# An attention and expert-layer kernel: probabilities times values issued for two key tiles at a time, embedding steps in pairs

## The chip, the cores and the metric

One core of a Trainium2 chip runs the whole program. The metric is the device time of one execution in microseconds (us); lower is better.

## The reference

Eight images `x` (64 channels, 128 time steps, 64 variables each) become tokens, 32 text tokens are put behind them, and one attention layer and one layer of experts follow:

```python
def reference(x, txt, ...):
    h = _L0_tok_ref(x, L0_tok_W)              # patches of 16, rfft, linear map to 64: 1024 tokens
    h = jnp.concatenate([h, txt], axis=1)     # 8 x 1056 x 64
    h = h + _L0_attn_ref(_layernorm(h), ...)  # 4 heads of 16
    h = h + _L0_ffn_ref(_layernorm(h), ...)   # 8 experts, the top 2 weighted
    return h

def _L0_attn_ref(x, w_qkv, w_proj, b_proj):
    ...
    attn = jnp.einsum('bhnd,bhmd->bhnm', q, k) * SCALE
    attn = jax.nn.softmax(attn, axis=-1)
    out = jnp.einsum('bhnm,bhmd->bhnd', attn, v)
    ...
    return out @ w_proj.T + b_proj
```

## The kernel before, in words

The program has a start (set-up and the first pair of images), an attention stage of eight **slots**, one per image, and an expert stage. All engines walk through the same units and steps (`run_phase1`), each issuing its own part.

A slot has 99 **units** in three **chunks** of queries (384, 384 and 288 of the 1056), 33 units each. The first unit of a chunk scores the 32 text keys for all four heads (L1181), each of the other 32 one key tile of 128 and one head (L1185). ScalarE turns each into probabilities (L920, L927). Three banks take the scores in turn, so the score of unit u waits for the exponential of unit u - 3. Four units, one key tile with its four heads, make a **group**; a slot has 24 groups, and their probabilities go round in three buffers.

`heads_times_v` multiplies a group's probabilities with the values (**PV**, L1163, fp32: eight matmuls, two passes for each of four heads, the heads in four column strips of 32) and adds to one bank for the chunk; after the chunk's eighth group L1168 adds the text keys and ScalarE empties the bank at the seventh unit of the next chunk (L912). `weigh_unit` says at which unit a group is issued; `PV_LAG` is the distance to the unit at which the group's chunk or tile begins.

Between the units every engine takes **side steps** (`side_steps`, with tables `AT_...` of units), and the steps of the row maxima (`max_steps`, spread over the units by `MAX_PLACE`). Within a unit the order is: score, steps of the maxima, PV, side steps.

- *Maxima.* For the next chunk of queries, TensorE makes scores in one of three banks (L1222, 512 keys at a time; L1228 and L1233 for the text keys and text queries), and VectorE reduces each (L1035, L1038, L1043). The matmul for maximum n waits for the reduction of maximum n - 3. In units 0 to 67 four of five units have one, later about every second. After a chunk's last maximum VectorE makes the negated maximum in three bf16 parts (L1049 to L1065), and the step `shift` (L1244) turns them on TensorE, at units 26, 52 and 90; VectorE copies the result (L1074) and three DMAs write it into the query stack, which the next chunk's first score waits for.
- *Embedding.* In slots 0, 2 and 4 the next pair of images is made into tokens: for each of two halves eight steps (`embed`, L1199) of four matmuls 128 x 64 by 128 x 512 (fp32: two images, two passes each) add up in the one bank of the side steps. The units are in `AT_EMBED`; the last step of a half is part of the first two steps of `AT_TOKENISE`.
- *Others.* Values of the next image (L1280, L1284) at units 0 and 3, output projection of the image before (`finish`, L1300) at units 27, 30 and 33, query and key projection (L1276) at units 36, 39 and 42 in odd slots and 92, 94 and 97 in even ones. Slot 6 has no projection; in slot 7 there are no maxima for a next image, and the layer norm of the expert stage begins (L457, L508).

Of the kernel before, what the change touches and what calls it, by code (L numbers as in the profile page):

```python
# [21 lines left out]
H, DH = 4, 16  # L22
# [6 lines left out]
KT = IMG // P  # L29
# [8 lines left out]
UNITS = NCH * UPC  # L38
GROUPS = NCH * KT
# [19 lines left out]
AT_FINISH = [27, 30, 33]  # L59
AT_SPREAD = [0, 2, 2]  # L60
AT_STACK = [1, 3]
AT_EMBED = [list(range(34, 49, 2)), list(range(50, 65, 2))]
AT_VARY = [74, 75, 76]
AT_ROOT = [77, 78, 79, 80]
AT_TOKENISE = [AT_EMBED[0][-1], AT_EMBED[1][-1], 66, 68, 70, 72, AT_VARY[-1], 86, 88, 90]
# [46 lines left out]
    return found  # L112


PV_LAG = 2 * H

N_SETUP = 13
SHIFT_DMAS = TPC
# [7 lines left out]
def build(nc, x, txt, tok_w, w_qkv, w_proj, b_proj, gate_w, gate_b, w1, b1, w2, b2, consts, out):  # L126
    with ExitStack() as ctx:
# [169 lines left out]
        def side_steps(u, stages, b, par, q, g):  # L297

            ahead = q + 1 if par else q + 2
            order = []  # L300
            for i in range(3):
                if "finish" in stages and u == AT_SPREAD[i]:
                    order.append(("spread", i, b - 1, 1 - par, q, g))
            for i in range(2):
                if "following" in stages and u == AT_STACK[i] + (AT_FIRST["project"][-1] if "first" in stages else 0):
                    order.append(("stack", i, b + 1, 1 - par, q + 1, g))
            if u == AT_RECIP and "finish" in stages:
                order.append(("recip", 0, b - 1, 1 - par, q, g))
            if "load" in stages and u in AT_LOAD["load"]:
                order.append(("load", AT_LOAD["load"].index(u), None, None, q + 2, g))  # L310
            if "first" in stages and u in AT_LOAD["first"]:
                order.append(("load", X_EARLY + AT_LOAD["first"].index(u), None, None, 1, g))
            if "first" in stages and u == AT_FFN:
                order.append(("ffn", 0, None, None, None, g))
            for name, stage, at, t, tpar, pair in (
                    ("first", "project", AT_FIRST["project"], b + 1, 1 - par, q + 1),
                    ("first", "values", AT_FIRST["values"], b + 1, 1 - par, q + 1),
                    ("values", "values", AT_VALUES, b + 1, 1 - par, q + 1),
                    ("finish", "finish", AT_FINISH, b - 1, 1 - par, q),
                    ("tokenise", "tokenise", AT_TOKENISE, None, None, q + 2),  # L320
                    ("project", "project", AT_PROJECT["odd" if par else "even"], b + 2, par, ahead)):
                if name in stages:
                    if stage == "finish" and u in AT_NORMALISE:
                        order.append(("normalise", AT_NORMALISE.index(u), t, tpar, pair, g))
                    if stage == "tokenise" and u in AT_VARY[:-1]:
                        order.append(("vary", AT_VARY.index(u), None, None, pair, g))
                    if u in at:
                        order.append((stage, at.index(u), t, tpar, pair, g))
                    if stage == "tokenise":
                        for i in range(2):  # L330
                            if u in AT_EMBED[i][:-1]:
                                order.append(("embed", (i, AT_EMBED[i].index(u)), None, None, pair, g))
                        if u in AT_ROOT:
                            order.append(("root", 1 + AT_ROOT.index(u), None, None, pair, g))
                    g = g + USES[stage]
            return order
# [399 lines left out]
        with nc.Block() as block:  # L736
# [396 lines left out]
            def _(pe):  # L1133
# [18 lines left out]
                def heads_times_v(b, par, group, g):  # L1152

                    qc, kt = divmod(group, KT)
                    n = QW[qc]
                    pe.wait_ge(exp_done, UNITS * b + UPC * qc + 1 + H * kt + H)
                    if kt == 0:
                        at_least(pe, o_free, NCH * b + qc)
                        if qc == 0:

                            pe.wait_ge(side_free, g)
                    for h in range(H):
                        last = nc.tensor.matmul(o_bank[32 * h:32 * h + 32, 0:n], v_tiles[par][:, kt, h, :],  # L1163
                                                probs[:, group % 3, h, 0:n], start=(kt == 0), stop=False,
                                                skip_group_check=True)
                    last.then_inc(pv_done, 1)
                    if kt == KT - 1:
                        nc.tensor.matmul(o_bank[:, 0:n], v_tail[par][:, :], probs_tail[qc][:, 0:n], start=False, stop=True,  # L1168
                                         skip_group_check=True).then_inc(o_ready, 1)
# [18 lines left out]

                def weigh_unit(b, par, u, g):
                    chunk_of, step = divmod(u - PV_LAG, UPC)  # L1190
                    if chunk_of >= 0 and step % H == 0 and step < H * KT:
                        heads_times_v(b, par, KT * chunk_of + step // H, g)

                def embed(bank, half, part):

# [209 lines left out]
```

## Time and profile before

| | us |
|---|---|
| median of 2 runs (887.7 and 892.65) | 890.17 |
| the profiled execution's own time | 891.45 |
| its span, first to last instruction | 889.6 |
| TensorE matmuls busy | 801.3 |
| VectorE busy | 557.6 |
| ScalarE busy | 462.9 |
| GpSimd busy | 131.8 |

The span lies inside the execution's time; what is left (1.85 us) is around it. Busy times of engines overlap. PE is TensorE's matmuls, PEld its weight loads, DVE VectorE, ACT ScalarE, POOL GpSimd, SP SyncE. The attention stage's slots start at about 95, 199, 264, 354, 419, 508, 573 and 635 us, and the expert stage follows at 705.

### The profile page before, as it was taken

How to read it: one execution, taken by the hardware profiler on the slowest of the kernel's cores; microseconds unless marked ns; L12 is line 12 of the kernel's file. 1: busy time of each engine (PE TensorE's matmuls, PEld its weight loads, DVE VectorE, ACT ScalarE, POOL GpSimd, SP SyncE). 2: the span in 40 equal slices, each digit the busy share in tenths (PEclk: the TensorE clock that was granted, in tenths of full speed). 3: DMA queues.
4: the chain of work that ended last, by engine and by line, in shares of the span. 5: the costliest groups of instructions: out<-in, count | busy, mean ns of one | idle time of the engine just before them, and what ended most of it. 6: DMA issues, size and time to landing. Idle time of an engine off the chain costs nothing.

```text
span 889.6 us, 14564 instructions
## 1 busy us (share of the span) xinstructions
PE 801.3 (90%) x5448; PEld 314.8 (35%) x5448; DVE 557.6 (63%) x1193; ACT 462.9 (52%) x1061; POOL 131.8 (15%) x148
## 2 busy tenths in 40 slices
PE   1946899999999999999999999999998899999995
PEld 1331332333342234334223423433334354545442
DVE  5036564558879457887944788788883266565632
ACT  0110254536666454666645466657764745464662
POOL 0010100011101001110100111010010045354564
PEclk9955589969999999999999999999999999999998
DMA  9339260106556100655510060150000554646471
GB/s 186 73 48 171 56 76 7 31 2 96 109 95 80 50 1 2 103 106 96 75 49 1 8 83 2 23 84 32 10 8 1 98 116 90 134 98 126 96 153 24
DMA packets 61933, 60.05 MB, mean 67 GB/s; under 512 B 23839, under 2 KB 54055, under 8 KB 61863
## 3 DMA queue, kind: packets, MB, share of 16 engines
q1 hardware_dynamic: 59264, 57.58, 36.5%
q10 hardware_dynamic: 2599, 1.54, 1.3%
q8 instruction: 43, 0.70, 0.4%
q14 instruction: 27, 0.22, 0.1%
HBM read 38.88 MB, written 2.57 MB: 47 GB/s over the span
## 4 chain that ended last, share of the span: by engine, by line
PE 74%; DVE 14%; ACT 4%; DMA 3%; issue 3%; POOL 0%; ACTq 0%; SPq 0%; POOLq 0%
PE bank L1163 14%; PE bank L1185 13%; PE bank L1222 10%; PE bank L1199 7%; PE bank L1331 6%; PE bank L1314 6%; DVE max_parts L1035 4%; PE bank L1276 2%; PE bank L1168 2%; ACT probs L927 2%; PE bank L457 2%; PE bank L1300 2%; PE bank L508 2%; PE bank L1280 2%; DMA k_stack<-part 1%
## 5 line engine op out<-in xcount | busy, mean ns | idle before, releaser
L1035 DVE TENSOR_REDUCE max_parts<-bank 128x1 f32<-128x512 f32 x512 | 331.1, 684 | 140.3 <-PE bank L1222 138.2
L927 ACT ACTIVATE probs<-bank 128x384 f32<-128x384 f32 (+1 forms) x768 | 312.4, 465 | 189.8 <-PE bank L1185 188.5
L1185 PE MATMUL bank<-q_stack,k_stack 99*128 99x384 bf16 (+1 forms) x768 | 227.3, 323 | 5.4 <-ACT probs L927 5.1
L1222 PE MATMUL bank<-k_stack,q_stack 96*128 96x512 bf16 x512 | 205.0, 403 | 13.6 <-DMA k_stack<-part 10.7
L1163 PE MATMUL bank<-probs,v_tiles 128*32 128x384 f32 (+1 forms) x1536 | 158.1, 485 | 2.2 <-ACT heads_out L912 2.1
L1185 PEld LDWEIGHTS bank<-q_stack,k_stack 99*128 99x128 bf16 x768 | 72.7, 99 | 200.6 <-ACT probs L927 151.4
L975 ACT ACTIVATE hid<-bank,biases 128x704 f32<-128x704 f32 x96 | 77.6, 844 | 58.4 <-PE bank L1331 58.1
L1123 DVE SCALAR_TENSOR_TENSOR prod<-bank,biases,cwb 128x352 f32<-128x352 f32 x96 | 55.3, 579 | 66.0 <-PE bank L1314 58.7
L876 POOL TENSOR_TENSOR acc<-acc,prod 128x352 f32<-128x352 f32 x84 | 78.3, 932 | 61.4 <-DVE prod L1123 57.4
L856 POOL TENSOR_TENSOR part<-qk_rest,part 128x352 bf16<-128x352 f32 x24 | 20.4, 852 | 372.8 <-DVE part L1083 372.8
L1222 PEld LDWEIGHTS bank<-k_stack,q_stack 96*128 96x128 bf16 x512 | 50.7, 99 | 57.5 <-DVE max_parts L1035 24.0
L1199 PE MATMUL bank<-x,tok_m 128*64 128x512 f32 x256 | 68.9, 637 | 1.7 <-DVE tok_m L1017 1.1
L1314 PE MATMUL bank<-hid,w_sb 128*64 128x352 f32 x384 | 67.8, 472 | 1.5 <-DVE prod L1123 1.5
L862 POOL TENSOR_TENSOR on<-heads_out,recip 128x352 f32<-128x352 f32 x24 | 21.9, 936 | 237.2 <-DMA recip<-recip_rows 237.2
L1163 PEld LDWEIGHTS bank<-probs,v_tiles 128*32 128x32 f32 x1536 | 30.9, 109 | 62.6 <-ACT probs L927 41.6
L1331 PE MATMUL bank<-xn_odd,w_sb 64*128 64x352 f32 x192 | 36.2, 495 | 0.6 <-ACT hid L975 0.6
L1331 PE MATMUL bank<-xn,w_sb 64*128 64x352 f32 x192 | 35.2, 483 | 0.6 <-ACT hid L975 0.6
L1314 PEld LDWEIGHTS bank<-hid,w_sb 128*64 128x64 f32 x384 | 23.2, 136 | 34.4 <-issue 28.4
L920 ACT ACTIVATE probs_tail<-bank 128x384 f32<-128x384 f32 (+1 forms) x24 | 11.1, 463 | 43.1 <-PE bank L1181 43.1
L508 PE MATMUL bank<-ident_half,root_part 128*64 128x128 bf16 (+1 forms) x432 | 18.1, 231 | 12.6 <-DVE root_part L498 8.7
L936 ACT ACTIVATE part<-bank 128x352 bf16<-128x352 f32 x24 | 11.1, 464 | 31.4 <-PE bank L1276 31.1
L1276 PE MATMUL bank<-xn,qkT 64*128 64x352 f32 x48 | 24.1, 594 | 1.0 <-DVE xn L1096 0.6
(146 smaller groups left out, 585.8 us busy)
## 6 DMA issues: line engine op xcount, KB each, us to landing
cwb<-gates_by_expert SPq DMA_DIRECT2D x24, 704.0 KB, 11.1
x<-in_x SPq DMA_DIRECT2D x48, 256.0 KB, 7.0
q_stack<-part SPq DMA_DIRECT2D x48, 132.0 KB, 4.6
k_stack<-part SPq DMA_DIRECT2D x42, 132.0 KB, 5.1
x<-in_x SPq DMA_DIRECT2D x4, 576.0 KB, 12.5
h_res<-h_new SPq DMA_DIRECT2D x4, 528.0 KB, 3.0
recip<-recip_rows SPq DMA_DIRECT2D x32, 66.0 KB, 2.5
h_all<-h_res SPq DMA_DIRECT2D x4, 528.0 KB, 4.0
```

The costliest lines, as they stand in the source:

```text
L876: nc.gpsimd.tensor_tensor(dst, h2_all[:, p, chunk[c]] if e == 0 else dst, prod[:, n % N_PROD, :], ALU.add).then_inc(summed, 1)
L927: nc.scalar.activation(probs[:, group % 3, h, 0:n], src, ACT.Exp, scale=SCALE).then_inc(exp_done, 1)
L975: nc.scalar.activation(hid[:, n % N_HID, :, :], psum[:, first:first + 2, 0:CH], ACT.Gelu, bias=b1_sb[:, e:e + 1]).then_inc(gelu_done, 1)
L1035: nc.vector.tensor_reduce(max_parts[:, c, H * j + h, i % 2:i % 2 + 1], src[:, :], AX.X, ALU.max)\
L1123: nc.vector.scalar_tensor_tensor(out=prod[:, n % N_PROD, :], in0=banks[4 + n % 2][:, 0:CH], scalar=b2_sb[:, e:e + 1], in1=cwb[p % 2][:, e, ...
L1163: last = nc.tensor.matmul(o_bank[32 * h:32 * h + 32, 0:n], v_tiles[par][:, kt, h, :], probs[:, group % 3, h, 0:n], start=(kt == 0), stop=F ...
L1185: last = nc.tensor.matmul(bank[:, 0:n], ks[par][0:ROWS + 3, h, P * kt:P * kt + P], qs[par][0:ROWS + 3, h, QC[qc]], start=True, stop=True)
L1199: last = nc.tensor.matmul(bank[D * bp:D * bp + D, :], tok_m[:, part, :], xt[bp][:, first:first + NPATCH // 2, t4, :], start=(part == 0), s ...
L1222: last = nc.tensor.matmul(bank[:, :], queries(h, j), ks[par][0:ROWS, h, HALF * (i % 2):HALF * (i % 2) + HALF], start=True, stop=True)
L1276: last = nc.tensor.matmul(bank[:, 0:CH], qkT[rows, :], xn[rows, chunk[i]], start=True, stop=True)
L1314: last = nc.tensor.matmul(banks[4 + n % 2][D * bp:D * bp + D, 0:CH], w2_sb[:, m % E, :], hid[:, n % N_HID, bp, :], start=True, stop=True)
L1331: last = nc.tensor.matmul(banks[2 * (n % 2) + bp][:, 0:CH], w1_sb[rows, e, :], xn2[p % 2][rows, chunk[c]], start=True, stop=True)
```

## The change

`PV_LAG` grows from 8 units to 11. PV is issued at every eighth unit of the 33, and then for two groups one after the other; the last but one group of the slot gets a line of its own at unit 98, where it stood before, and the last one still follows after the units. The embedding steps of a half are issued two at a time, at four units instead of eight, so the step that completes a half is at units 47 and 63 instead of 48 and 64. The loop over the embedding steps moves ahead of the other token steps in a unit, and lets a unit appear twice. Five lines are added in all, so the lines behind have other numbers: after, PV is L1165, its text part L1170, scores are L1183 and L1187, embedding is L1204, maxima are L1227 to L1238, the shift is L1249.

```diff
-AT_EMBED = [list(range(34, 49, 2)), list(range(50, 65, 2))]
+AT_EMBED = [[34, 34, 38, 38, 41, 41, 47, 47], [50, 50, 55, 55, 58, 58, 63, 63]]
...
-PV_LAG = 2 * H
+PV_LAG = 2 * H + 3
...
+                    if stage == "tokenise":
+                        for i in range(2):
+                            for part, at_part in enumerate(AT_EMBED[i][:-1]):
+                                if u == at_part:
+                                    order.append(("embed", (i, part), None, None, pair, g))
                     if stage == "tokenise" and u in AT_VARY[:-1]:
                         order.append(("vary", AT_VARY.index(u), None, None, pair, g))
                     if u in at:
                         order.append((stage, at.index(u), t, tpar, pair, g))
                     if stage == "tokenise":
-                        for i in range(2):
-                            if u in AT_EMBED[i][:-1]:
-                                order.append(("embed", (i, AT_EMBED[i].index(u)), None, None, pair, g))
                         if u in AT_ROOT:
...
                     chunk_of, step = divmod(u - PV_LAG, UPC)
-                    if chunk_of >= 0 and step % H == 0 and step < H * KT:
+                    if chunk_of >= 0 and step % (2 * H) == 0 and step < H * KT:
                         heads_times_v(b, par, KT * chunk_of + step // H, g)
+                        heads_times_v(b, par, KT * chunk_of + step // H + 1, g)
+                    if u == UNITS - 1:
+                        heads_times_v(b, par, GROUPS - 2, g)
```

On TensorE, units 20 to 26 of a slot, from the PV of unit 20 to the shift, read before (`x4` are the four heads, `k_stack,q_stack` are maxima, `q_stack,k_stack` scores, 36x128 is the shift):

```order
L1163 MATMUL bank<-probs,v_tiles 32x384 x4
L1185 MATMUL bank<-q_stack,k_stack 128x384
L1222 MATMUL bank<-k_stack,q_stack 128x512
L1185 MATMUL bank<-q_stack,k_stack 128x384
L1228 MATMUL bank<-k_stack,q_stack 128x32 x12
L1185 MATMUL bank<-q_stack,k_stack 128x384
L1222 MATMUL bank<-k_stack,q_stack 128x512
L1185 MATMUL bank<-q_stack,k_stack 128x384
L1222 MATMUL bank<-k_stack,q_stack 128x512
L1163 MATMUL bank<-probs,v_tiles 32x384 x4
L1185 MATMUL bank<-q_stack,k_stack 128x384 x2
L1244 MATMUL bank<-ident_half,neg_part 36x128
```

and the same stretch after, from the pair of unit 19:

```order
L1165 MATMUL bank<-probs,v_tiles 32x384 x8
L1187 MATMUL bank<-q_stack,k_stack 128x384 x2
L1227 MATMUL bank<-k_stack,q_stack 128x512
L1187 MATMUL bank<-q_stack,k_stack 128x384
L1233 MATMUL bank<-k_stack,q_stack 128x32 x12
L1187 MATMUL bank<-q_stack,k_stack 128x384
L1227 MATMUL bank<-k_stack,q_stack 128x512
L1187 MATMUL bank<-q_stack,k_stack 128x384
L1227 MATMUL bank<-k_stack,q_stack 128x512
L1187 MATMUL bank<-q_stack,k_stack 128x384 x2
L1249 MATMUL bank<-ident_half,neg_part 36x128
```

The PV groups of units 20 and 24 have left the stretch: one stands ahead of it with its partner, the other behind the shift, at unit 27.

In a slot with embedding, units 36 (from its embedding step) to 41 read before on TensorE (`x,tok_m` are embedding steps, of two images each):

```order
L1199 MATMUL bank<-x,tok_m 64x512 x2
L1185 MATMUL bank<-q_stack,k_stack 128x384
L1222 MATMUL bank<-k_stack,q_stack 128x512
L1185 MATMUL bank<-q_stack,k_stack 128x384
L1222 MATMUL bank<-k_stack,q_stack 128x512
L1199 MATMUL bank<-x,tok_m 64x512 x2
L1185 MATMUL bank<-q_stack,k_stack 128x384
L1222 MATMUL bank<-k_stack,q_stack 128x512
L1185 MATMUL bank<-q_stack,k_stack 128x384
L1199 MATMUL bank<-x,tok_m 64x512 x2
```

and after, units 38 (from its embedding pair) to 41:

```order
L1204 MATMUL bank<-x,tok_m 64x512 x4
L1187 MATMUL bank<-q_stack,k_stack 128x384
L1227 MATMUL bank<-k_stack,q_stack 128x512
L1187 MATMUL bank<-q_stack,k_stack 128x384 x2
L1227 MATMUL bank<-k_stack,q_stack 128x512
L1204 MATMUL bank<-x,tok_m 64x512 x4
```

Two steps stand together, with three scores between one pair and the next, where single steps had two.

## Rows read from the trace of the kernel before

**Rows 1.** The page: span, busy time of engines, granted TensorE clock in 40 slices.

```profile
span 889.6 us, 14564 instructions
PE 801.3 (90%) x5448; PEld 314.8 (35%) x5448; DVE 557.6 (63%) x1193; ACT 462.9 (52%) x1061; POOL 131.8 (15%) x148
...
PEclk9955589969999999999999999999999999999998
```

**Rows 2.** Busy time by stretch: slot 1 and slot 2.

```profile
core 0: us, PE busy (x) PEld busy (x) DVE busy (x) ACT busy (x) POOL busy (x), PEclk, DMA share, GB/s
199.20:263.50 64.30, 62.13 (x455) 22.69 (x454) 51.78 (x102) 42.43 (x110) 5.27 (x6) 1.00 0.61 101
263.50:353.80 90.30, 86.79 (x603) 30.50 (x602) 58.67 (x123) 47.50 (x118) 5.03 (x6) 0.98 0.19 35
```

**Rows 3.** Timeline, units 57 to 61 of slot 1: start, duration, engine, line, operands.

```profile
241.47 0.34 PE L1185 MATMUL bank<-q_stack,k_stack 99*128 99x384 bf16 x1
...
241.64 0.38 PE L1222 MATMUL bank<-k_stack,q_stack 96*128 96x512 bf16 x1
...
241.86 0.33 PE L1185 MATMUL bank<-q_stack,k_stack 99*128 99x384 bf16 x1
...
242.06 1.89 DVE L1035 TENSOR_REDUCE max_parts<-bank 128x1 f32<-128x512 f32 x3 [0.31 <-PE bank L1222]
...
242.62 0.33 PE L1185 MATMUL bank<-q_stack,k_stack 99*128 99x384 bf16 x1
...
242.88 0.85 PE L1163 MATMUL bank<-probs,v_tiles 128*32 128x384 f32 x8
...
243.67 0.34 PE L1185 MATMUL bank<-q_stack,k_stack 99*128 99x384 bf16 x1
```

**Rows 4.** Timeline, weight loads of the uninterrupted run of embedding steps at the start.

```profile
30.05 0.14 PEld L1199 LDWEIGHTS bank<-x,tok_m 128*64 128x64 f32 x2 [0.29 <-issue]
30.48 0.14 PEld L1199 LDWEIGHTS bank<-x,tok_m 128*64 128x64 f32 x2 [0.29 <-issue]
30.91 0.14 PEld L1199 LDWEIGHTS bank<-x,tok_m 128*64 128x64 f32 x2 [0.29 <-issue]
```

**Rows 5.** Timeline, a lone embedding step of slot 2 and the score behind it.

```profile
303.12 1.08 PE L1199 MATMUL bank<-x,tok_m 128*64 128x512 f32 x4
...
304.13 0.34 PE L1185 MATMUL bank<-q_stack,k_stack 99*128 99x384 bf16 x1
```

**Rows 6.** Timeline, weight loads of the two PV groups that end slot 1.

```profile
261.54 0.16 PEld L1163 LDWEIGHTS bank<-probs,v_tiles 128*32 128x32 f32 x8
...
262.24 0.16 PEld L1163 LDWEIGHTS bank<-probs,v_tiles 128*32 128x32 f32 x8 [0.55 <-ACT probs L927]
```

**Rows 7.** Timeline, units 20 to 26 of slot 1, to the shift.

```profile
211.77 0.33 PE L1185 MATMUL bank<-q_stack,k_stack 99*128 99x384 bf16 x1
...
213.41 0.69 DVE L1035 TENSOR_REDUCE max_parts<-bank 128x1 f32<-128x512 f32 x1 [0.32 <-PE bank L1222]
...
215.65 0.65 DVE L1065 TENSOR_TENSOR neg_part<-neg_rest,neg_part 128x12 bf16<-128x12 f32 x1
...
216.44 0.22 PE L1244 MATMUL bank<-ident_half,neg_part 128*36 128x128 bf16 x1 [0.63 <-DVE neg_part L1065]
```

**Rows 8.** Timeline, units 49 to 52 of slot 1, to the shift.

```profile
235.92 0.38 PE L1222 MATMUL bank<-k_stack,q_stack 96*128 96x512 bf16 x1 [0.46 <-DVE max_tail L1043]
...
237.20 0.18 DVE L1065 TENSOR_TENSOR neg_part<-neg_rest,neg_part 128x24 bf16<-128x24 f32 x1
...
237.82 0.23 PE L1244 MATMUL bank<-ident_half,neg_part 128*36 128x128 bf16 x1
```

**Rows 9.** Timeline, the exponentials of four units in slot 7.

```profile
699.24 1.32 ACT L927 ACTIVATE probs<-bank 128x288 f32<-128x288 f32 x4 [0.33 <-PE bank L1185]
```

**Rows 10.** Timeline, unit 60 of slot 7.

```profile
681.05 0.69 PE L508 MATMUL bank<-ident_half,root_part 128*64 128x128 bf16 x18 [1.53 <-DVE root_part L498]
```

**Rows 11.** Waits in total: time, times, longest.

```profile
PE bank L1244 <- DVE neg_part L1065: 9.7, 13, 2.1
```

## The prediction

> **What bounds the kernel now.** I read the page first, then the busy time by stretch, then the timeline of single cycles, then the waits. The page shows TensorE busy 801.3 us of a span of 889.6, and its clock at the upper level nearly everywhere after the start [rows 1]. By stretch [rows 2]: a slot without embedding (slot 1) has TensorE busy 62.1 of 64.3 us, VectorE 51.8, ScalarE 42.4. A slot with embedding (slot 2) has 86.8, 58.7 and 47.5 of 90.3. So TensorE bounds the attention stage, but in slot 1 VectorE has only 12 us to spare. What TensorE may run ahead is short: three banks of scores, three of maxima.
>
> A quiet cycle of four units [rows 3] reads so. A score is followed by a maximum matmul after 0.17 us, that one by the next score after 0.22. The last score is followed by PV (probabilities times values, L1163) after 0.26, so going into PV costs 0.26 - 0.17 = 0.09. PV starts at 242.88, the next score at 243.67: 0.79. What should it take? An uninterrupted run of embedding steps starts one every 0.86 us (the first of two loads at 30.05, at 30.91) [rows 4]. A step is 2 x 512 columns in sequence, so 0.84 ns a column, the upper clock level of 2.4 GHz. A PV group is 2 x 384 columns in sequence (four heads side by side): 0.645. Leaving PV therefore costs 0.145. A lone embedding step takes 1.01 (303.12 to 304.13) [rows 5], so leaving costs 0.15 there.
>
> **The change part by part.** It adds and removes no arithmetic, and the order on VectorE, ScalarE, GpSimd and the DMA queues is as before. On TensorE it makes neighbours of groups that stood apart.
>
> *Pairs of PV.* 22 of a slot's 24 groups stood alone, and the last two were already together. Now there are 11 more pairs per slot, 88 in all, each saving one way in and one out, 0.09 + 0.145 = 0.235: 20.7 us. No pair was measured without a wait: the one at a slot's end starts its groups 0.70 apart (261.54, 262.24), but the second waited for ScalarE [rows 6]. By that row the saving is 0, by the embedding run the full 0.235. I take the latter, whose steps follow without a wait.
>
> *Pairs of embedding steps.* Eight runs fewer per embedded slot, slots 0, 2 and 4: 24 x (0.09 + 0.15) = 5.8 us. Together 26.4.
>
> *Waits of the new order itself.* None by its semaphores. At unit 11 the score already waited for the exponential of unit 8, the last that the second group of a pair needs. The exponentials of unit 13, which overwrite the first group's buffer, come after the pair anyway.
>
> *What hid behind the lone groups.* Here the gain goes. A PV group gave VectorE and ScalarE 0.88 us to catch up after each four units. Now eight units come in one burst and then 1.5 us at once.
>
> (a) Maxima. A reduction starts 0.42 after its matmul (241.64, 242.06) and three take 1.89, so 0.60 apart, 0.69 each [rows 3]. A bank is free when its reduction ends; for the hand-over I add 0.06, between 0 and the 0.14 from the chain's end to the shift in [rows 7] (215.65 + 0.65 to 216.44), so 0.75 after the reduction's start. Units 12 to 19 hold seven maxima. Counted from score 12, the first reductions start at 0.58, 1.18 and 1.78. The fifth maximum would be issued at 1.86 and may at 1.93; the sixth and seventh are held 0.22 each. That is 0.50. VectorE then has three queued, 1.9 us, but the next reduction comes only 0.31 + 1.43 + 0.17 + 0.42 = 2.3 us after the last matmul: it idles, and what was lost is not won back. Before, the same sum is 1.7: no wait. Such bare runs are units 12 to 19 in all eight slots, 53 to 60 in slots 1, 3, 5 and 6, and 36 to 43 in slots 6 and 7; elsewhere embedding, projection or the ends of the maxima break the burst. 14 x 0.50 = 7.0.
>
> (b) The shift of the next chunk's queries, at unit 26. It waits for the row maxima and VectorE's chain of small operations. Score 20 starts at 211.77, the first reduction of the stretch at 213.41, the chain ends with 215.65 + 0.65, and the shift's matmul is at 216.44, having waited 0.63 [rows 7]. From reduction to shift: 3.03. In the new order no PV lies between units 20 and 26, so that reduction starts 0.17 + 0.17 + 0.42 = 0.76 after score 20 and the shift comes at 3.79, against 4.67 now. That is 0.88 shorter, while two groups, 2 x 0.88 = 1.75, have moved out: 0.88 lost. Bounds: 0 if the chain came early, 1.75 if VectorE had queued work. 8 x 0.88 = 7.0.
>
> (c) The shift at unit 52. TensorE reaches it just after the chain: maximum at 235.92, chain end 237.20 + 0.18, shift at 237.82 [rows 8]. Without the PV group of unit 49 it would be there 0.88 earlier, and waits 0.57. In slots 1, 3, 5 and 6: 2.3. In the embedded slots an embedding pair covers it, but the maximum of unit 49 loses the embedding step of unit 48 before it; its wait for the tail maximum is then some 0.5, as in slot 1 [rows 8]: 3 x 0.5 = 1.5.
>
> (d) Exponentials. In slot 7 ScalarE already idles 0.33 per PV and otherwise sets the pace [rows 9]: after a pair it starts as late and then has eight to do. I estimate 0.3 us per slot in the narrow last chunk, 0.7 in slot 7: 2.8; and 0.2 in the first burst of each slot (11 units instead of 8): 1.6.
>
> (e) In slot 7 TensorE waits for the roots of the next stage, 1.53 us [rows 10]. The pair of unit 60 falls into this wait where one group stood between: 0.9 back.
>
> New waits: 7.0 + 7.0 + 2.3 + 1.5 + 2.8 + 1.6 - 0.9 = 21.3. Net gain: 26.4 - 21.3 = 5.1 us. The profiled execution took 891.45 us, 1.3 above the median of the two runs shown, 890.17. 891.45 - 5.1 = 886.4; I say 886.
>
> **A rule weighed against a row.** In the embedding run the two loads of 0.14 us come every 0.43 and the steps keep the pace of the columns alone, so the next step's weights load under the matmuls in flight [rows 4]. The Trainium skill ("TensorE: Matmul & The Clock Gate", section "Part 3: Packing small matmuls — row/col tiling") says that a weight load overlaps matmuls in flight only when its row group differs. PV and embedding use all 128 rows, so by that rule the second group of a pair would load in the open; the trace does not bear it out for embedding, and it makes the second rival below.
>
> **The rivals.**
> 1. *The bursts are absorbed.* For it: VectorE and ScalarE have 12 and 22 us idle in slot 1 [rows 2]. Against it: three banks hold 1.9 us, the gap is 2.3. Without any new wait: 891.45 - 26.4 = 865.
> 2. *The second group's weights are not hidden.* Eight loads take 0.16 us [rows 6]. Then a pair saves 0.235 - 0.16 = 0.075, and 88 x 0.16 = 14.1 come back: 900.5. For it: no PV run stands in the trace. Against it: rows 4.
> 3. *Slower: VectorE feeds late after every pair.* If none of the first eight pairs of a slot is relieved, each pays 0.50, and each of the two shifts 0.88: 5.8 per slot, 46 in all, less 26.4: 911. It decides for slower as soon as the new waits pass 3.3 us per slot (26.4 / 8); my sum is 2.7. For it: VectorE is at 81% in slot 1. Against it: in slot 2 it has 32 us to spare [rows 2].
>
> **How the numbers follow.** My forecast has 0.65, with its own range of 876 to 897 (the new waits half as large again, or half). Rival 1 has 0.14, rival 2 has 0.10, rival 3 has 0.06; 0.05 is for what I don't see. The range for 8 in 10 reaches to rival 2 and not to 1 and 3: 873 to 901. About 2% is what a measurement of this kernel can tell from no change: under 872.4 or over 908. Faster 0.15 (rival 1 and the edge of the forecast), slower 0.05, the rest 0.80. That the groups do stand in pairs the new order shows, so a change without effect is no case of its own.
>
> **What would show it.** Right: in a quiet pair the second group starts 0.64 to 0.66 after the first; the score after it 0.79 later; VectorE idles about 0.5 to 0.6 once per eight units instead of 0.31 per four; TensorE's wait for the shift's chain grows from 9.7 us [rows 11] to about 16; unit 36 of slot 1 comes later by half a microsecond, counted with the PV work done, and slots 2 and 4 are some 2 us shorter. Wrong: slot 1 shorter by over 2 us (rival 1); groups of a pair 0.80 apart without a wait (rival 2); slots 2 and 4 no shorter (rival 3).

## The result and the profile after

The changed kernel took 898.39 us (median; 895.11 to 904.44), the kernel before 889.75 in the runs beside it: 1.0108 times as long, with a 95% interval of 1.0072 to 1.0144. The forecast was 5 us faster; it is some 9.6 us slower, clear of noise by its interval, though less than the 2% that the prediction took for what a measurement can tell from no change. Ratios, here and below, compare the runs of the faster of the two states in which executions of a kernel fall. The profiled execution took 898.17 us, 1.8 of them outside its span.

The page of the kernel after:

```profile
span 896.4 us, 14564 instructions
...
PE 797.0 (89%) x5448; PEld 331.1 (37%) x5448; DVE 549.1 (61%) x1193; ACT 452.4 (50%) x1061; POOL 131.8 (15%) x148
...
PEclk9955599899999999999999999999998999999998
```

Against [rows 1]: TensorE is busy 4 us less, and the span is 6.8 longer. So TensorE did get its work done in less time, and stands idle some 11 us more.

Busy time by stretch, after: slots 1, 2 and 3 (the table's first two rows are what [rows 2] showed of before).

```profile
193.50:258.85 65.35, 61.60 (x456) 23.98 (x456) 50.52 (x102) 41.32 (x110) 5.50 (x7) 1.00 0.59 100
258.85:351.10 92.25, 86.01 (x599) 33.30 (x598) 57.49 (x123) 45.73 (x118) 5.00 (x6) 0.96 0.19 34
351.10:418.40 67.30, 63.16 (x459) 24.20 (x458) 50.92 (x102) 41.33 (x110) 5.51 (x7) 0.97 0.58 97
```

Slot 1 went from 64.3 to 65.35 us with its clock at the upper level throughout. Slot 2 went from 90.3 to 92.25, where 2 us less were forecast. Slot 3 has the work of slot 1 and takes 2 us more than it; its mean granted clock is 0.97.

*A pair by itself is what was forecast.* The timeline after, units 15 to 20 of slot 1, up to the pair of unit 19 and past it:

```profile
203.61 0.32 PE L1187 MATMUL bank<-q_stack,k_stack 99*128 99x384 bf16 x1
203.77 0.38 PE L1227 MATMUL bank<-k_stack,q_stack 96*128 96x512 bf16 x1
...
204.22 0.39 PE L1227 MATMUL bank<-k_stack,q_stack 96*128 96x512 bf16 x1
...
204.81 0.10 PEld L1227 LDWEIGHTS bank<-k_stack,q_stack 96*128 96x128 bf16 x1 [0.37 <-DVE max_parts L1037]
204.82 0.39 PE L1227 MATMUL bank<-k_stack,q_stack 96*128 96x512 bf16 x1
...
205.41 0.39 PE L1227 MATMUL bank<-k_stack,q_stack 96*128 96x512 bf16 x1
...
205.74 1.50 PE L1165 MATMUL bank<-probs,v_tiles 128*32 128x384 f32 x16
...
207.16 0.50 PE L1187 MATMUL bank<-q_stack,k_stack 99*128 99x384 bf16 x2
...
207.92 0.69 DVE L1037 TENSOR_REDUCE max_parts<-bank 128x1 f32<-128x512 f32 x1 [0.77 <-PE bank L1227]
```

Two groups take 207.16 - 205.74 = 1.42 us to the next score; the sum had 0.645 + 0.645 + 0.145 = 1.435. Ahead of them stands what the pair costs: the four maximum matmuls start 0.45, 0.60 and 0.59 apart, where an unheld unit takes 0.39. Their weights wait for VectorE's reductions, 0.60 apart as in [rows 3]. That is 0.06 + 0.21 + 0.20 = 0.47 us, forecast as 0.50. VectorE then idles 0.77 (forecast 0.5 to 0.6): the time is not won back.

*The shift waits longer, in total as forecast.* The waits in total, after, against [rows 11]:

```profile
PE bank L1249 <- DVE neg_part L1067: 16.0, 14, 2.1
```

From 9.7 to 16.0; "about 16" was written down. That they agree is partly luck: the prediction's own terms for this wait, 7.0 in (b) and 2.3 in (c), add up to 19.0. Summed over the slots of the two traces, the wait at unit 26 grew by 5.0 us, that at unit 52 by 4 x 0.52 = 2.1, and four waits of 0.16 at unit 90 went. The shift of unit 52 in slot 1, without a wait in [rows 8], is now:

```profile
232.74 0.22 PE L1249 MATMUL bank<-ident_half,neg_part 128*36 128x128 bf16 x1 [0.52 <-DVE neg_part L1067]
```

*What was not forecast stands right behind that wait.* The timeline after, unit 26 of slot 3, where the same instructions stand as in [rows 7]:

```profile
366.70 2.70 POOL L864 TENSOR_TENSOR on<-heads_out,recip 128x352 f32<-128x352 f32 x3 [15.35 <-DMA recip<-recip_rows]
...
366.94 0.17 DVE L1060 CAST neg_part<-negm 128x12 bf16<-128x12 f32 x1
367.14 0.51 DVE L1062 TENSOR_TENSOR neg_rest<-negm,neg_part 128x12 f32<-128x12 f32 x1
...
367.69 0.17 DVE L1065 CAST neg_part<-neg_rest 128x12 bf16<-128x12 f32 x1
367.89 0.65 DVE L1067 TENSOR_TENSOR neg_part<-neg_rest,neg_part 128x12 bf16<-128x12 f32 x1
...
368.69 0.22 PE L1249 MATMUL bank<-ident_half,neg_part 128*36 128x128 bf16 x1 [1.51 <-DVE neg_part L1067]
...
369.74 2.79 PE L1165 MATMUL bank<-probs,v_tiles 128*32 128x384 f32 x16
```

and the busy time and granted clock of this place (the number before the DMA share is the clock):

```profile
365.00:369.00 4.00, 2.49 (x24) 1.22 (x22) 3.30 (x8) 2.79 (x7) 2.30 (x3) 1.00 0.86 136
369.00:372.50 3.50, 3.47 (x19) 0.74 (x18) 1.54 (x4) 0.49 (x1) 0.40 (x1) 0.51 0.73 80
372.50:376.00 3.50, 3.50 (x21) 1.16 (x17) 2.70 (x5) 1.92 (x5) 0.00 (x0) 1.00 0.60 142
```

TensorE waits 1.51 us for the shift's operand, is busy 2.49 of 4 us around it, and then has a mean clock of 0.51, the 1.2 GHz level, over the 3.5 us of the second line. The pair of unit 27 falls into this stretch and takes 2.79 us instead of the 1.50 of slot 1. In slots 2, 3, 4 and 5 of this execution the clock falls there (waits of 1.78, 1.51, 1.73 and 1.44 us); in slots 1, 6 and 7 the shift waited 1.11, 1.42 and 1.23 us and the clock stayed up. In the execution of before none of these places has a fall.

More waits have no counterpart in the sum. The projection at unit 42 of slot 1:

```profile
224.96 0.51 DVE L1082 TENSOR_TENSOR qk_rest<-bank,part 128x352 f32<-128x352 f32 x1
...
225.53 0.86 PE L1281 MATMUL bank<-xn,qkT 64*128 64x352 f32 x2 [0.64 <-DVE qk_rest L1082]
```

It writes the one bank of the side steps, which VectorE has still to read from the step before. In slots 3 and 5 it waits as long. Before, the PV group of unit 41 stood ahead of it, and it did not wait; the group is now part of unit 44's pair:

```profile
229.67 0.85 PE L1163 MATMUL bank<-probs,v_tiles 128*32 128x384 f32 x8
...
230.94 0.86 PE L1276 MATMUL bank<-xn,qkT 64*128 64x352 f32 x2
```

And the statistics of the new tokens, units 70, 72 and 74 of slot 2:

```profile
325.54 0.86 PE L1298 MATMUL bank<-h_new,cst 128*128 128x352 f32 x2 [0.22 <-ACT sq L967]
...
327.31 0.86 PE L1298 MATMUL bank<-h_new,cst 128*128 128x352 f32 x2 [0.44 <-ACT sq L967]
...
329.07 0.83 PE L459 MATMUL bank<-cst,sq 128*128 128x2 f32 x6 [0.44 <-ACT sq L967]
```

The same three steps before:

```profile
329.07 0.76 PE L1293 MATMUL bank<-h_new,cst 128*128 128x352 f32 x2
...
330.74 0.86 PE L1293 MATMUL bank<-h_new,cst 128*128 128x352 f32 x2 [0.44 <-ACT sq L965]
...
331.99 0.69 PE L1163 MATMUL bank<-probs,v_tiles 128*32 128x288 f32 x8
332.61 0.83 PE L457 MATMUL bank<-cst,sq 128*128 128x2 f32 x6
```

Only the second waited, 0.44 us; ahead of the first and the third stood the PV groups of units 69 and 73, which gave ScalarE time to finish. The 0.22 and the other 0.44 are new, and stand in slots 0 and 4 too. A smaller wait of the kind: in slots 2 and 4 the first embedding steps, at unit 34, wait 0.80 us for VectorE to read the bank, 0.29 before; the PV group of unit 32 no longer stands ahead of them.

### The profile page after: what moved, and what is told of

The parts are those of the page before. It is cut to its first block, busy times and chain, and to the rows that moved or that the text cites. A ratio compares the mean times of both kernels' runs of the same rounds, so it can differ in the third digit from the quotient of the medians.

```text
span 896.4 us, 14564 instructions
## 1 busy us (share of the span) xinstructions
PE 797.0 (89%) x5448; PEld 331.1 (37%) x5448; DVE 549.1 (61%) x1193; ACT 452.4 (50%) x1061; POOL 131.8 (15%) x148
## 4 chain that ended last, share of the span: by engine, by line
PE 72%; DVE 14%; ACT 5%; issue 3%; DMA 3%; ACTq 1%; POOL 0%; SPq 0%; POOLq 0%
PE bank L1165 15%; PE bank L1187 12%; PE bank L1227 10%; PE bank L1204 7%; PE bank L1319 6%; PE bank L1336 6%; DVE max_parts L1037 5%; ACT probs L929 2%; PE bank L1170 2%; PE bank L1281 2%; PE bank L459 2%; PE bank L1305 2%; PE bank L510 2%; PE bank L1285 2%; DMA k_stack<-part 1%
## 5 line engine op out<-in xcount | busy, mean ns | idle before, releaser
L1037 DVE TENSOR_REDUCE max_parts<-bank 128x1 f32<-128x512 f32 x512 | 324.0, 682 | 146.7 <-PE bank L1227 145.5
L929 ACT ACTIVATE probs<-bank 128x384 f32<-128x384 f32 (+1 forms) x768 | 302.7, 473 | 214.1 <-PE bank L1187 213.2
L1187 PE MATMUL bank<-q_stack,k_stack 99*128 99x384 bf16 (+1 forms) x768 | 228.4, 323 | 6.8 <-ACT probs L929 5.4
L1227 PE MATMUL bank<-k_stack,q_stack 96*128 96x512 bf16 x512 | 205.2, 405 | 15.9 <-DMA k_stack<-part 10.7
L1165 PE MATMUL bank<-probs,v_tiles 128*32 128x384 f32 (+1 forms) x1536 | 144.1, 492 | 0.1
L1187 PEld LDWEIGHTS bank<-q_stack,k_stack 99*128 99x128 bf16 x768 | 72.1, 100 | 161.0 <-ACT probs L929 71.4
L1227 PEld LDWEIGHTS bank<-k_stack,q_stack 96*128 96x128 bf16 x512 | 50.8, 100 | 74.5 <-DVE max_parts L1037 32.3
L1204 PE MATMUL bank<-x,tok_m 128*64 128x512 f32 x256 | 63.4, 628 | 2.7 <-DVE h_res L1106 1.6
L1165 PEld LDWEIGHTS bank<-probs,v_tiles 128*32 128x32 f32 x1536 | 40.7, 112 | 58.6 <-issue 25.4
L1204 PEld LDWEIGHTS bank<-x,tok_m 128*64 128x64 f32 x256 | 16.9, 142 | 35.7 <-issue 34.5
L1281 PE MATMUL bank<-xn,qkT 64*128 64x352 f32 x48 | 22.1, 549 | 3.1 <-DVE qk_rest L1082 2.5
```

The lines of the kernel that those rows point to most:

```text
L929: nc.scalar.activation(probs[:, group % 3, h, 0:n], src, ACT.Exp, scale=SCALE).then_inc(exp_done, 1)
L1037: nc.vector.tensor_reduce(max_parts[:, c, H * j + h, i % 2:i % 2 + 1], src[:, :], AX.X, ALU.max)\
L1187: last = nc.tensor.matmul(bank[:, 0:n], ks[par][0:ROWS + 3, h, P * kt:P * kt + P], qs[par][0:ROWS + 3, h, QC[qc]], start=True, stop=True)
L1204: last = nc.tensor.matmul(bank[D * bp:D * bp + D, :], tok_m[:, part, :], xt[bp][:, first:first + NPATCH // 2, t4, :], start=(part == 0), s ...
L1227: last = nc.tensor.matmul(bank[:, :], queries(h, j), ks[par][0:ROWS, h, HALF * (i % 2):HALF * (i % 2) + HALF], start=True, stop=True)
L1281: last = nc.tensor.matmul(bank[:, 0:CH], qkT[rows, :], xn[rows, chunk[i]], start=True, stop=True)
```

## The experiments

The kernels measured together share their runs of before, so each ratio is to runs beside it (with medians of 889.75, 889.2, 887.78 and 888.67 us). A column needs a word: each run gives its span and its mean granted clock, and span x (1 - clock) x 2 is the time spent at the lower level, which is half of the upper. Within the kernels, over all 167 runs, each us more of it goes with 0.33 us of span (correlation 0.9), and most of it (some 70 to 80 us in the traces of before and after) lies ahead of slot 1. The last column takes that out: the span that the runs' mean would have at 100 us of it, by that slope (standard error 0.2 to 0.8). It is an estimate from rows of results, not a measured time, and what a fall inside a slot costs need not follow that slope (see the filler below). The runs beside the change's own result have no clock on record; in the row of before the last two columns are from the 59 runs beside the experiments.

| kernel | median us | ratio to before, 95% interval | lower level, us | span at 100 us |
|---|---|---|---|---|
| before | 889.75 | 1 | 103 | 885.3 |
| after | 898.39 | 1.0108 [1.0072, 1.0144] | 114 | 891.4 |
| embed pairs only | 879.9 | 0.9924 [0.989, 0.9958] | 95 | 879.9 |
| PV pairs only | 900.59 | 1.0148 [1.0098, 1.0198] | 116 | 894.1 |
| filler before the shift | 895.76 | 1.0070 [1.0036, 1.0103] | 111 | 889.8 |
| lone groups at the first shift | 888.62 | 1.0018 [0.9986, 1.0051] | 107 | 884.9 |
| one group behind the shift | 891.57 | 1.0038 [0.9999, 1.0077] | 107 | 886.8 |
| shift two units later | 907.96 | 1.0192 [1.0136, 1.0249] | 140 | 894.4 |
| lone in the last third | 893.22 | 1.0070 [1.0032, 1.0108] | 110 | 888.8 |
| mixed pairs | 875.21 | 0.9827 [0.9778, 0.9876] | 90 | 876.9 |
| lone in the middle third | 894.74 | 1.0072 [1.0039, 1.0104] | 114 | 887.4 |
| mixed pairs and unit 35 | 881.99 | 0.9936 [0.9898, 0.9974] | 103 | 880.1 |

So, by the slope, the 9.6 us of the change are some 6 at an equal clock and 11 x 0.33 = 3.6 of clock.

**Which half costs? Embedding pairs alone.** PV goes back to its own units.

```diff
-PV_LAG = 2 * H + 3
+PV_LAG = 2 * H
...
-                    if chunk_of >= 0 and step % (2 * H) == 0 and step < H * KT:
+                    if chunk_of >= 0 and step % H == 0 and step < H * KT:
```

> Only the embedding steps in pairs, PV as before. Theory A (the loss comes from waits that the lone PV groups had covered, and from stretches at the lower clock level that the wait at unit 26 brings on): 5.8 us saved, 1.5 lost at unit 49, so about 4 us faster than before (ratio 0.995), and the wait for the shift at unit 26 as before, about 10 us in all. Theory C (the embedding pairs are what costs, through the units 34 and 49 and the last third of the embedded slots): 3 to 6 us slower than before.

Measured 0.9924: faster than before. The embedding pairs are not what costs. The middle third of slot 2 (units 33 to 65), in the kernel with embedding pairs alone and, in the second fence, after the whole change; before it was 38.22 us:

```profile
280.61:317.98 37.37, 36.34 (x217) 10.86 (x216) 19.08 (x39) 15.34 (x35) 0.00 (x0) 1.00 0.08 30
```

```profile
283.80:320.56 36.76, 35.51 (x213) 11.38 (x213) 18.92 (x39) 15.12 (x36) 0.00 (x0) 1.00 0.08 31
```

Here both pairings gain, 0.85 us by the one and 0.6 more by the other.

**PV pairs alone.** `AT_EMBED` as before.

```diff
-AT_EMBED = [[34, 34, 38, 38, 41, 41, 47, 47], [50, 50, 55, 55, 58, 58, 63, 63]]
+AT_EMBED = [list(range(34, 49, 2)), list(range(50, 65, 2))]
```

> Only PV in pairs, embedding steps as before. Theory A: slower than the full change by the 4 us that the embedding pairs bring, about 13 us slower than before (ratio 1.014). Theory C: the same as before, within 3 us.

Measured 1.0148: the loss is the PV pairs'. At an equal clock they cost 8.7 us alone. The embedding pairs are worth 5.4 alone and 2.7 beside the PV pairs (894.1 - 891.4).

**Does the clock fall because TensorE stands idle ahead of the shift?** Five matmuls of 128 x 512 whose result nobody reads are put into the wait, ahead of the shift of unit 26. They add work and leave none out.

```diff
+                    if u == 26:
+                        at_least(pe, side_free, g + (5 if b == 0 else 0 if b == B - 1 else 2))
+                        for _ in range(5):
+                            nc.tensor.matmul(side_bank[:, :], ks[par][0:ROWS, 0, 0:P], qs[par][0:ROWS, 0, 0:512],
+                                             start=True, stop=True, skip_group_check=True)
```

> The full change, with five extra matmuls (128x512, result not used) on TensorE at unit 26 ahead of the shift, so 1.1 us of its wait is filled with work; nothing is left out. Theory A: the clock does not fall at unit 27 any more, where in the profiled run it fell in four slots, 1.3 to 1.9 us each: 5 to 7 us faster than the change, about 892; the pair at unit 27 takes 1.5 us in every slot. Rival B (the bursts between pairs themselves cost, by the ring of maxima and scores): no change, 898, or slower by up to 8 x 1.1.

Measured 1.0070, some 3 us better than the change; 5 to 7 were expected. The profiled execution, with a span of 888.4, agrees with theory A. Unit 26 of slot 3 there, busy time by stretch:

```profile
363.00:366.50 3.50, 3.44 (x24) 1.20 (x25) 3.33 (x10) 1.82 (x5) 2.75 (x3) 1.00 1.09 121
366.50:370.00 3.50, 3.50 (x21) 1.10 (x13) 2.24 (x5) 1.44 (x4) 0.00 (x0) 1.00 0.65 74
```

The clock stays up behind the shift, in slots 2 to 5 alike, and the pair takes 1.50 us again. But that execution had 94 us at the lower level, the fewest of its twelve; their median is 111, against 114 after the change. So the execution that was traced has no fall where the idle stretch was filled; that the filler removes them from one run to the next is not shown, and where the others of those runs lie was not traced.

The traces also say what a fall there costs. The first third of slot 2, after the change and with the filler:

```profile
258.85:283.80 24.95, 22.48 (x153) 8.83 (x152) 18.32 (x33) 14.55 (x39) 2.70 (x3) 0.93 0.57 78
258.01:281.58 23.57, 22.09 (x157) 9.04 (x157) 18.39 (x33) 14.54 (x39) 2.71 (x3) 1.00 0.59 83
```

The 1.4 us between them are more than 3.4 us at the lower level cost by the slope, 1.1. Slots 1 to 6 together, before, after the change and with the filler:

```profile
199.23:635.34 436.11, 418.23 (x3008) 150.58 (x3007) 323.25 (x648) 263.33 (x673) 29.02 (x33) 1.00 0.33 56
193.50:640.50 447.00, 419.41 (x3007) 162.42 (x3007) 316.01 (x648) 255.57 (x673) 29.23 (x34) 0.98 0.32 55
192.65:633.19 440.54, 418.51 (x3038) 163.44 (x3038) 316.34 (x648) 255.19 (x673) 29.29 (x34) 1.00 0.32 55
```

These slots took 10.9 us longer after the change. With the filler, and so with the clock as high as before, 4.4 us are left; 6.5 went with the falls. These are single executions, and the split differs from the 6 and 3.6 of the slope.

**Two groups beside the first shift.** Groups 2 to 5 stand alone again, at units 16, 20, 24 and 28; the other pairs stay.

```diff
+UNPAIRED = (19, 27)
+LONE = {16: 2, 20: 3, 24: 4, 28: 5}
...
+                    elif u in LONE:
+                        heads_times_v(b, par, LONE[u], g)
+                    elif chunk_of >= 0 and step % (2 * H) == 0 and step < H * KT and u not in UNPAIRED:
```

> The full change, but groups 2 to 5 of each slot alone at units 16, 20, 24 and 28 as before, so that PV stands ahead of the shift of unit 26 again. Theory A: the longer shift wait (0.6 us in 7 slots), the clock falls behind it (1.3 to 1.9 us in four slots) and the ring wait of units 18 and 19 (0.44 in 8 slots) go, two pair savings of 0.23 in 8 slots are given up: 4 + 6 + 3.5 - 3.7, about 10 us faster than the change, 888. Rival B: only the ring wait goes, and the savings given up cancel it: 898.

Measured 888.62 us, 1.0018, as expected. Undoing two of eleven new pairs in a slot brings back nearly the whole loss against before; the other pairs cost too, as the thirds below show, but about as much as the embedding pairs gain.

**One group alone.** Embedding pairs, every PV group alone, and only group 4 moved from unit 24 to 27, behind the shift, without a partner. This and the kernels that follow set the unit of each group by a function:

```diff
+def lone(group):
+    return 2 * H + UPC * (group // KT) + H * (group % KT)
+
+def paired(group):
+    return UNITS - 1 if group == GROUPS - 2 else 2 * H + 3 + UPC * (group // KT) + 2 * H * (group % KT // 2)
+
+def pv_unit(b, group):
+    return 27 if group == 4 else lone(group)
...
+                    for group in range(GROUPS - 1):
+                        if pv_unit(b, group) == u:
+                            heads_times_v(b, par, group, g)
```

> Embedding pairs, PV alone as before, and one single group of each slot moved: group 4 from unit 24 to unit 27, behind the shift of unit 26. No PV pairing is saved. Theory A (waits uncovered, and clock falls behind them): TensorE reaches the shift 0.88 us earlier and waits that much longer, 0.6 to 0.88 in each of 7 or 8 slots, 5 to 7 us, and in some slots the clock falls behind it: 886 to 892, against 879.9 without the move; the wait for VectorE's chain about 16 us in the profile. Rival B (bursts): a burst is at most 7 units once per slot, so no more than 1 or 2 us: 880 to 882.

Measured 1.0038 against 0.9924 for embedding pairs alone. No pair was added and none removed, and it costs 10 us, or 886.8 - 879.9 = 6.9 at an equal clock. Term (b) of the prediction said 7.0. The wait of this kernel:

```profile
PE bank L1257 <- DVE neg_part L1078: 15.4, 14, 2.1
```

It was 8.9 us without the move, 6.5 less. The clock's share comes on top: 107 us at the lower level against 95.

**A later shift.** If the shift waits, let it stand two units later.

```diff
-MAX_START = -41 * WQ
+MAX_START = -39 * WQ
...
-        FIRST_NORM = dict(zip([50, 51, 52, 54, 55, 56, 57, 58, 60, 62, 64, 66, 68, 70, 72, 74, 76, 78, 81],
+        FIRST_NORM = dict(zip([52, 53, 54, 55, 56, 57, 58, 59, 60, 62, 64, 66, 68, 70, 72, 74, 76, 78, 81],
```

> The full change, with all steps of the maxima two units later (and the first norm steps of the last slot up to two units later, as they wait for the last shift), so that the pair of unit 27 stands between the last maximum and the shift, now at unit 28, and the pair of unit 52 ahead of the shift at 54. Theory A: the wait at the first shift goes (about 1.5 us in 7 slots, of which the ring wait may take some), and the clock falls at unit 27: 6 to 11 us faster than the change, 887 to 892, unless the first score of the next chunk then waits for the DMA. Rival B: the bursts are the same, 898.

A miss, by the condition that the expectation named: 907.96 us, 1.0192. The waits:

```profile
PE bank L1183 <- DMA q_stack<-m_part: 19.8, 10, 2.7
...
PE bank L1249 <- DVE neg_part L1067: 5.2, 6, 2.1
```

The shift's own wait fell from 16.0 to 5.2 us, and the next chunk's first score now waits 19.8 for the DMAs that write the shifted maxima. Between unit 26 and unit 33 there are no two units to spare. The time at the lower level grew to 140 us.

**The last third of the embedded slots.** Groups from 14 on stand alone in slots 0, 2 and 4.

```diff
+    return (lone if b in (0, 2, 4) and group >= 14 else paired)(group)
```

> The full change, with PV alone as before in the last third of the three slots with embedding, where the statistics of the tokens follow one another. Theory A: the waits of units 70, 74 and 77 (1.0 to 1.8 us per slot) go and three pair savings of 0.2 are lost: 0.5 to 1 us per slot, and the clock fall in that third of slots 2 and 4 (1.3 us each, where it comes): 2 to 5 us faster than the change, 893 to 896. Rival B: nothing gained, 0.6 us per slot lost: 900.

Measured 893.22 us, 1.0070, as expected. The last thirds of slots 2 and 4 go from 30.55 and 30.03 us to 28.4 and 28.2, as long as before, though the clock fell once in each of them here as it did after the change. Group 14 moves to unit 65 with this, so the middle thirds grow by 0.67 each.

**The middle third of the other slots.** Groups 8 to 13 stand alone in slots 1, 3, 5, 6 and 7.

```diff
+    return (lone if b not in (0, 2, 4) and 8 <= group < 14 else paired)(group)
```

> The full change, with groups 8 to 13 alone as before in the slots without embedding. Theory A: the waits there go (unit 42 for VectorE's read of the projection, 0.72 in slots 1, 3 and 5; the shift at unit 52, 0.59 in four slots; the ring at units 59 and 60, 0.44), three pair savings of 0.23 per slot are lost: 0.9 in slots 1, 3 and 5, 0.6 in slot 6, 3 to 4 us faster than the change, 894. Rival (projection gives VectorE time, as the prediction had it): the shift and the ring alone, less the savings, 0.3 us per slot: 897.

Measured 894.74 us, 1.0072. The middle thirds of slots 1, 3 and 5 go from 24.72 to 23.76 us (before: 23.79), that of slot 6 from 22.06 to 21.46, all with the clock at the upper level. Slot 1's, after the change and in this kernel:

```profile
216.32:241.04 24.72, 23.02 (x156) 8.34 (x155) 19.43 (x43) 15.23 (x37) 2.56 (x3) 1.00 0.57 111
216.79:240.55 23.76, 23.31 (x157) 7.93 (x157) 19.62 (x43) 15.72 (x38) 2.55 (x3) 1.00 0.56 112
```

**Pairs only where they gain.** Embedding pairs; PV pairs in the middle third of the embedded slots and in the last third of the others; else alone.

```diff
+    embedded = b in (0, 2, 4)
+    return (paired if (8 <= group < 14 if embedded else group >= 14) else lone)(group)
```

> Embedding pairs everywhere; PV in pairs only where no wait stands right behind the place that a lone group leaves: in the middle third of the slots with embedding (0.6 us each in the profile) and in the last third of the others (0.46 us each, counted with the one group more that this third then has); alone as before elsewhere. Theory A: 3 to 4 us faster than embedding pairs alone: 876, ratio 0.988. Rival B: pairs cost wherever they stand: 882 or more.

Measured 875.21 us, 0.9827 [0.9778, 0.9876]: faster than both kernels. The thirds of its slot 3:

```profile
339.62:364.67 25.05, 23.34 (x159) 8.65 (x162) 19.41 (x35) 15.46 (x39) 2.95 (x4) 0.93 0.65 98
364.67:387.79 23.12, 22.67 (x151) 7.57 (x144) 19.04 (x42) 15.25 (x37) 2.56 (x3) 1.00 0.51 96
387.79:405.55 17.76, 17.53 (x152) 7.01 (x151) 13.37 (x27) 11.45 (x35) 0.00 (x0) 1.00 0.61 103
```

The first row warns against reading the clock too simply: here too it fell once behind the shift (0.93 over the third, 25.05 us where the same third of slot 2 takes 23.01), with every group of the third alone.

**One more pair.** The same, with groups 6 and 7 paired at unit 35 as well.

```diff
+    return (paired if group in (6, 7) or (8 <= group < 14 if embedded else group >= 14) else lone)(group)
```

> The mixed pairs, and groups 6 and 7 together at unit 35 in every slot. If the product of unit 32 covered no wait: 8 x 0.23, 1.8 us faster than the mixed pairs, 873. If it covered one (the first score of the chunk waits for the shift's DMA, or the projection at unit 36 for its bank): 875 to 880.

Measured 881.99 us, 0.9936 [0.9898, 0.9974]: 3.2 us more at an equal clock instead of 1.9 less, and 13 us more at the lower level. In slots 3 and 5 the chunk's first score, unit 33, waits for the shift's DMAs, 0.72 and 0.86 us, and does not in the mixed pairs; in slots 2 and 4 the first embedding steps wait 0.62 for VectorE instead of 0.29. The group that stood at unit 32 covered these waits. They make 2.2 us, of 3.2 lost and 1.9 not saved; where the rest is was not found.

## Why the prediction missed the sign

*Savings.* A pair saves what was forecast: 1.42 us for two groups against the 1.43 of the sum, so rival 2 (1.59) falls. The Trainium skill ("TensorE: Matmul & The Clock Gate", section "Part 3: Packing small matmuls — row/col tiling") has a weight load overlap matmuls in flight only when its row group differs. The trace disagrees: the second group's eight loads, all on 128 rows like the first group's, add nothing to the 1.42 us. The embedding term, 5.8, measured 5.4 alone at an equal clock and 2.7 beside the PV pairs. In slot 2's middle third, where the steps are, pairing them gains 0.85 us alone and, beside the PV pairs, 0.75 (37.52 with PV pairs alone, 36.77 after); so neither the rest of the 5.4 nor the difference between the two values stands there, and where they come from was not found.

*Rings and shift, (a) and (b).* Right in mechanism, and near in size: 0.47 for 0.50 in the stretch shown; with one group moved, 6.5 in the traced waits and 6.9 at an equal clock, for 7.0. In the whole change the wait at unit 26 grew by 5.0 only. By undoing both at once (groups 2 to 5 alone: 6.5 us back at an equal clock, and 16 pairs x 0.235 = 3.8 of saving given up), the first thirds hold 10.3 us of new waits; (a) and (b) had 8 x 0.50 + 7.0 = 11.0 there. Some of the 10.3 may be clock that the slope leaves in: in the traces of the filler and of the lone groups, neither with a fall there, the first thirds of slots 1 to 6 are 139.9 and 136.0 us, which for eight slots makes 5.2 back, or 9.0 of waits. *(c)* also stands at unit 52: the shift in slot 1 waits 0.52, for 0.57.

*The step that failed* is a sentence in (a): "elsewhere embedding, projection or the ends of the maxima break the burst". It priced the other places at nothing. Slot 1 shows it with the clock up throughout: undoing the three pairs of units 44, 52 and 60 shortened its middle third by 24.72 - 23.76 = 0.96 us. The shift of unit 52 (0.52) and the burst of units 53 to 60 (0.48) were in the sum, the projection of unit 42 (0.64) was not; less three pair savings, 0.705, the three waits make 0.94. The same sums for all places, at an equal clock, from what each experiment got back plus the saving it gave up:

| place | got back | saving given up | new waits | forecast there |
|---|---|---|---|---|
| first thirds, units 16 to 28 | 6.5 | 3.8 | 10.3 | 11.0 |
| middle thirds of slots 1, 3, 5, 6, 7 | 4.0 | 15 x 0.235 = 3.5 | 7.5 | 4.4 |
| last thirds of slots 0, 2, 4 | 2.6 | 12 x 0.235 = 2.8 | 5.4 | 0.9 |
| unit 35, measured on the mixed pairs | 3.2 | 8 x 0.235 = 1.9 | 5.1 | 0 |

(4.4 is (a) in six stretches, 3.0, (c) at unit 52, 2.3, and (e), -0.9; 0.9 is (d) for three slots.) In the places that were said to be covered the side step itself waited: the projection of unit 42 for VectorE, the statistics for ScalarE (0.66 of the 1.8 us per slot is in the rows shown), the embedding steps of unit 34 for VectorE (0.80 for 0.29). The chunk's first score waits for its DMAs in the mixed pairs with unit 35; in the trace of the change it does so in slot 0 alone (0.61), so the last row cannot simply be carried over to the change. A side step does not only break a burst; it is fed by VectorE and ScalarE and needs the PV group ahead of it as much as a maximum does. If the savings are the forecast 26.4, all new waits together come to 26.4 + 6 = 32 us at an equal clock, where 21.3 were forecast. The first three rows hold 23.2 of them, the fourth 5.1 if it holds for the change. The terms for places that no experiment undid come to 5.0: unit 49 in the embedded slots 1.5, and of (d) 1.6 for the first bursts and 4 x 0.3 + 0.7 = 1.9 for the last chunks of the other five slots. That the parts add up to near 32 is no proof, as each row rests on the slope and has an error of some 0.5 us besides.

*The second miss* is the clock: no term had it. A longer wait for the shift was forecast, but not that the lower level could follow it, though the page of before has a fall within slot 0 (the 6 in the clock's row, [rows 1]). By the slope the clock is 3.6 of the 9.6 us; in the traced executions it is 6.5 of the 10.9 in slots 1 to 6. How the loss splits between waits and clock stays open between these two. By either, the waits alone, some 6 or 4.4 us, turn a forecast gain of 5 into a loss. That idle time ahead of the shift brings a fall is supported by one traced execution with the filler; it is not shown that it accounts for all of the 11 us more at the lower level.

*Rivals.* Rival 1 (bursts absorbed, 865) falls: slot 1 did not get shorter. Rival 3 had the right sign and the right marker (slots 2 and 4 no shorter), and its point of decision, 3.3 us of new waits per slot, was passed: 32 / 8 = 4.0, by the slope. Its place was wrong. It is not VectorE feeding late after each pair: in the embedded slots' middle third, where it had most time to spare, pairs gain, and those slots lose it again in their last third, to ScalarE, and behind the shift. Its chance of 0.06 was far too small for a sum whose threshold stood 0.6 us per slot above the forecast. The range of 873 to 901 held the time; the side on which it lay from 890 was wrong.

## What to carry to other kernels

A lone long step between short ones is also a pause in which the other engines catch up, and each place where it stood must be asked what was fed there, side steps included: a term priced at nothing needs the name of its cover as much as a term with a price. Pair such steps one stretch at a time and keep the pairs that gain: a mix, 0.9827, came out of the same edit that as a whole gave 1.0108. Where a change lengthens a wait of the busiest engine, price the clock behind it too.

## What the runs showed of the hardware

- After the change TensorE's granted clock fell to the 1.2 GHz level behind shift waits of 1.44 to 1.78 us (slots 2 to 5), inside a stage where TensorE is otherwise nearly always busy, and did not behind 1.11, 1.42 and 1.23 us (slots 1, 6 and 7). The length of the wait alone does not decide it: with one group behind the shift the clock stayed up behind 1.82 us (slot 5) and fell behind 2.04 (slot 4), and in the mixed pairs it fell behind 1.13 (slot 3). The lower level then lasted some 3.4 us, and a pair took up to 2.79 us instead of 1.50. What decides, and how these falls come and go from run to run of one kernel, stays open.
- VectorE's small operations with two inputs were held while GpSimd multiplied. In slot 3 the two casts take 0.17 us each; the operations with two inputs, L1062 and L1067, take 0.51 and 0.65, and end 0.05 and 0.04 us after the first and the second third of GpSimd's row of three multiplies (at 367.65, where 366.70 + 0.90 = 367.60, and at 368.54, where 366.70 + 1.80 = 368.50). With no GpSimd operation running, at unit 52 of slot 1, both take 0.18 on a larger tile (128 x 24; 231.98 and 232.41). The Trainium skill ("SBUF — State Buffer", section "🔬 SBUF: two separate sides") says that a VectorE operation with two inputs in SBUF and a GpSimd operation that reads SBUF exclude each other for a whole instruction; the trace agrees. So part of the shift's wait in slot 3 would be this collision: 0.51 - 0.18 = 0.33 us and 0.65 - 0.18 = 0.47 us. It is not new with the change: the 0.65 stood already in [rows 7].
